# A transformer layer's schedule on eight cores: a norm and a residual by subtile, a weight split and a weight rounding moved

## The chip, the cores and the metric

One Trainium2 chip; the program runs on all 8 cores, and each core computes one of the eight sequences by itself. The metric is device time, in microseconds (us), of the slowest core. Engines: PE (TensorE, matrix products into the eight PSUM banks), DVE (VectorE), ACT (ScalarE), POOL (GpSimd), SP (SyncE, which here only issues DMAs). Each engine runs its own list in order; they meet by semaphores.

## The reference, cut to what matters

```python
# x: (8, 1024, 256); 16 heads of 16; 16 experts of 256, top 8
x = x + layernorm(attention(layernorm(x)))       # causal softmax, then the projection W2, b2
h = layernorm(x)
scores = sigmoid(h @ gate_w.T); inds = top_k(scores + expert_bias, 8)
combine = picked scores / their sum * 2.826
y = sum over experts e of combine[e] * ((silu(h @ w_gate[e].T) * (h @ w_up[e].T)) @ w_down[e].T)
y = y + shared expert(h)
x = x + layernorm(y)
```

## The kernel before, in words

A core's 1024 tokens are two tiles of 512 (t = 0, 1), a tile is four subtiles of 128 (s = 0 to 3). Each product in full precision is three products of rounded parts (`three_products`, L281): hi by hi, hi by lo, lo by hi. So weights and activations are split: ACT or DVE rounds (the hi part), DVE or POOL subtracts (the lo part).

The attention runs in eight halves, n = 0 to 7, four heads by one tile of queries each (`HALVES`, L54): (0,0), (0,1), (1,0), (2,0), (3,0), (1,1), (2,1), (3,1). A half has first scores (queries by keys, for the row maxima, which DVE reduces, L958), second scores (keys by queries, whose exponentials ACT takes, L1087), values (PE, L1295, once per block of keys), and then a chain to its normalised output: collect (ACT, L1103), gather of the sums (a DMA that POOL issues, L700), inverse (DVE, L849), parts (POOL, three casts and two subtractions, L690 and L693), part_rows (three DMAs by SP, L614), norm (a product that spreads the inverses over the rows, PE, L1218), scale (DVE, L853), halves (ACT, L1073), low (POOL, L704).

The order of all this is made by a planner, `attention_schedule` (L133). Its clock is the score unit: every first score, second score or other piece of work that takes banks (`unit`, L168) is one tick. Everything else is put on a list with a due tick (`at`, L181) and enters the order when its tick comes. `WAY` (L152) holds the distances, counted from the norm of half 4 (`FIRST_TILE`), of tile 0's way to the experts: projection of four subtiles, moments (DVE, L309), root (POOL), znorm (ACT, four subtiles in one go, L344), residual (DVE, four additions L824 and four statistics L827, overlapped), x1norm (POOL: root L333, shift L336, four subtiles L351), transpose (PE, L1139), round, route and so on. `NEXT` (L128) holds what follows what. Every engine walks through the same list `ATTENTION` and does its own steps in that order, so a step stands behind all the earlier steps of its engine, and PE stands at a step until its inputs are there.

Around it stand:

- `SPLITS` (L162): the first four experts' weights (w = 0 to 3) are split by DVE during the attention, in three pieces each (`split`, L836: a cast L841, then a subtraction L843): w = 0 after the last values of half 2, w = 1 after half 5, w = 2 and 3 after half 6. A split takes the place of keys in `k_stack` that are no longer needed, and waits for its load.
- Two staging buffers hold loaded weights (`w_stage`). SP loads expert 0 (stage 0) after the negate step of half 1 (L630, L631), expert 1 (stage 1) after that of half 4, and expert w + 2 into the buffer that w leaves, once w is split (L636 to L639).
- Stage 1 also carries the projection's and the router's weights W2 and gate (L625, L626). ACT rounds them at the step maxima of half 1 (L1094 to L1098), and DVE subtracts at the step negate of half 2 (L973 to L976). ACT issues, behind its rounding, two of the DMAs that place the row maxima of half 1 (L1092).
- SP loads the stacked heads of the last group, 12 DMAs, in `load_stacks(3)` (L582) just ahead of expert 0's load.

After the attention come the experts (`experts_schedule`, L239): per tile and expert products, gate, down and accumulation.

```python
    SPLITS = {2: (0,), FIRST_TILE + 1: (1,), FIRST_TILE + 2: (2, 3)}
                    at(3 + 4 * (3 * i + a), "split", w, a)
```

## Time and profile before

| | |
|---|---|
| time, median of 3 runs | 524.48 us (523.75 to 525.21) |
| the profiled execution, its own time | 525.97 us |
| its span on the slowest core (core 1) | 524.1 us |
| spans of the eight cores | 518.3 to 524.1 us |
| busy, share of the span | PE 94%, PEld 74%, DVE 68%, ACT 38%, POOL 36% |
| granted TensorE clock, mean of core 1 | 0.981 |
| attention ends, experts begin (core 1) | 216.3 us after the start |

The page is of core 1. A busy share is an average: PE is busy nearly all the time over the experts, which are three fifths of the span, while in the attention its share falls in some stretches. A product's end is modelled, so a PE that is called busy may still be held up by a little. A wait is given with what ended it. The clock has two levels, 2.4 GHz (1.0) and 1.2 GHz (0.5); a mean between them says which part of a stretch lay at the lower one.

### The profile page before, as it was taken

To read this page: it belongs to the slowest core of one execution; us is meant where nothing else is said; L and a number is where in the kernel's file an instruction comes from. 1 tells how busy PE (TensorE), PEld (TensorE's weight loads), DVE (VectorE), ACT (ScalarE), POOL (GpSimd) and SP (SyncE) were. 2 spreads that over 40 slices of the span, in tenths; PEclk is the share of its full clock that TensorE was granted. 3 is DMA by queue.
4 is the path that set the end of the run, shared out by engine and by line. 5 is a ranking of instruction groups with operands and counts; after the bars stand their busy time and mean duration, and the time that the engine had idled before them with its cause. 6 is when DMAs were issued, how large, how long until landed. Compare 5 with 4: busy or idle time off the path is not lost.

```text
span 524.1 us, 7724 instructions; the slowest of 8 cores (518.3 to 524.1 us)
## 1 busy us (share of the span) xinstructions
PE 492.8 (94%) x2890; PEld 387.2 (74%) x2890; DVE 357.5 (68%) x731; ACT 201.1 (38%) x366; POOL 190.5 (36%) x219
## 2 busy tenths in 40 slices
PE   6898978998999799999999999999999999999993
PEld 3777754765657354688788888888888888888883
DVE  3688973589975955177768666575766666675776
ACT  3541246554562578433232323223222323232233
POOL 8983011343330422204009855423552255410013
PEclk9898989999999899999999999999999999999997
DMA  7266753022000012100001130011101110000002
GB/s 202 100 158 204 144 113 95 4 63 64 4 3 1 13 52 63 62 1 1 2 1 61 61 120 23 38 62 60 60 3 60 61 60 1 1 1 1 0 1 80
DMA packets 15100, 27.57 MB, mean 53 GB/s; under 512 B 5868, under 2 KB 8568, under 8 KB 15064
## 3 DMA queue, kind: packets, MB, share of 16 engines
q1 hardware_dynamic: 13704, 26.87, 17.3%
q0 software_dynamic: 1152, 0.20, 0.5%
q8 instruction: 23, 0.38, 0.3%
q14 instruction: 13, 0.11, 0.1%
q10 hardware_dynamic: 208, 0.02, 0.0%
HBM read 21.53 MB, written 5.24 MB: 51 GB/s over the span
## 4 chain that ended last, share of the span: by engine, by line
PE 80%; DVE 8%; DMA 5%; ACT 2%; issue 2%; SPq 2%; POOL 1%; ACTq 0%; POOLq 0%; DVEq 0%
PE banks L288 59%; PE banks L1193 11%; PE banks L1295 6%; DVE max L958 3%; PE banks L1197 2%; DMA x<-in_x 2%; DMA sums<-attn_raw 1%; DMA w_stage<-in_gate 1%; PE banks L1166 1%; ACT probs L1087 1%; SPq L599 1%; DMA qk_scratch<-qk_lo 1%; PE banks L1139 0%; PE banks L1218 0%; DVE qk_lo L773 0%
## 5 line engine op out<-in xcount | busy, mean ns | idle before, releaser
L288 PE MATMUL banks<-xT_hi,k_stack 128*128 128x512 f32 x544 | 176.7, 396 | 0.9 <-issue 0.8
L288 PEld LDWEIGHTS banks<-xT_hi,k_stack 128*128 128x128 f32 x544 | 102.3, 188 | 24.7 <-issue 1.6
L958 DVE TENSOR_REDUCE max<-banks 128x1 f32<-128x512 f32 (+3 forms) x160 | 93.1, 628 | 25.8 <-PE banks L1197 16.0
L288 PE MATMUL banks<-xT_lo,k_stack 128*128 128x512 f32 x272 | 107.5, 395 | 0.0
L1087 ACT ACTIVATE probs<-banks 128x512 f32<-128x512 f32 (+2 forms) x160 | 82.1, 559 | 64.3 <-PE banks L1197 47.9
L288 PEld LDWEIGHTS banks<-k_stack 128*128 128x128 f32 x816 | 101.9, 190 | 4.3 <-DVE k_stack L866 0.9
L288 PE MATMUL banks<-k_stack 128*128 128x256 f32 x816 | 103.2, 283 | 0.8 <-DVE k_stack L866 0.7
L1111 ACT ACTIVATE probs<-banks 128x512 f32<-128x512 f32 x68 | 40.7, 598 | 162.7 <-PE banks L288 162.6
L860 DVE SCALAR_TENSOR_TENSOR probs<-probs,banks 128x512 f32<-128x512 f32 x68 | 46.7, 687 | 78.1 <-ACT probs L1111 78.1
L713 POOL TENSOR_TENSOR k_stack<-w_stage,one 128x512 fp32r<-128x512 f32 x39 | 45.0, 1155 | 114.4 <-PE banks L288 114.4
L1193 PE MATMUL banks<-q_stack,k_stack 128*128 128x512 f32 (+2 forms) x192 | 65.1, 391 | 3.2 <-DVE max L958 3.2
L1193 PE MATMUL banks<-k_stack,q_stack 128*128 128x512 f32 (+2 forms) x192 | 63.4, 384 | 3.8 <-ACT probs L1087 2.9
L288 PEld LDWEIGHTS banks<-xT_lo,k_stack 128*128 128x128 f32 x272 | 51.2, 188 | 10.8
L1193 PEld LDWEIGHTS banks<-q_stack,k_stack 128*128 128x128 f32 x192 | 33.8, 192 | 33.0 <-DVE max L958 12.0
L1115 ACT ACTIVATE k_stack<-probs 128x512 fp32r<-128x512 f32 x68 | 42.7, 628 | 35.6 <-DVE probs L862 33.4
L891 DVE SCALAR_TENSOR_TENSOR probs<-banks,combine,probs 128x256 f32<-128x256 f32 x128 | 53.2, 476 | 2.7 <-PE banks L288 2.7
L717 POOL TENSOR_TENSOR k_stack<-w_stage,k_stack 128x512 fp32r<-128x512 f32 x39 | 50.8, 1302 | 3.0
L866 DVE TENSOR_TENSOR k_stack<-probs,k_stack 128x512 fp32r<-128x512 f32 x68 | 49.0, 722 | 3.0
L862 DVE SCALAR_TENSOR_TENSOR probs<-probs,banks 128x512 f32<-128x512 f32 x68 | 46.7, 687 | 2.3
L1193 PEld LDWEIGHTS banks<-k_stack,q_stack 128*128 128x128 f32 x192 | 35.0, 198 | 13.9 <-ACT probs L1087 4.6
L1295 PE MATMUL banks<-probs,v 128*32 128x512 f32 (+3 forms) x384 | 41.7, 507 | 3.2 <-ACT probs L1087 2.0
L552 POOL DMA_DIRECT2D q_stack<-neg_max x28 | 15.1, 543 | 59.9 <-DVE neg_max L947 59.9
(121 smaller groups left out, 448.0 us busy)
## 6 DMA issues: line engine op xcount, KB each, us to landing
w_stage<-in_w SPq DMA_DIRECT2D x17, 768.0 KB, 4.4
qk_scratch<-qk_hi SPq DMA_DIRECT2D x8, 256.0 KB, 2.3
qk_scratch<-qk_lo SPq DMA_DIRECT2D x8, 256.0 KB, 3.0
q_stack<-qk_scratch SPq DMA_DIRECT2D x12, 128.0 KB, 2.9
k_stack<-qk_scratch SPq DMA_DIRECT2D x6, 256.0 KB, 5.8
out<-x SPq DMA_DIRECT2D x4, 256.0 KB, 2.2
w_stage<-in_w SPq DMA_DIRECT2D x2, 384.0 KB, 9.3
w_stage<-in_place SPq DMA_DIRECT2D x1, 768.0 KB, 10.9
```

Of the source, the lines that this page charges most:

```text
L288: last = pe.matmul(out, a(c), b(c), start=(c == 0 and n == 0), stop=(c == chunks - 1 and n == 2))
L713: pool.tensor_tensor(wh[:, r, a].rearrange("p c n -> p (c n)"), es_[w % STAGES][:, a].rearrange("p c n -> p (c n)"), one[:].broadcast_to(( ...
L717: pool.tensor_tensor(wl[:, r, a], es_[w % STAGES][:, a], wh[:, r, a].bitcast(F32), ALU.subtract).then_inc(s_el, 1)
L860: dve.scalar_tensor_tensor(v[:, k], th[:, k], 1.0, ps_g[:, k], ALU.add, ALU.mult).then_inc(s_g, 1)
L862: dve.scalar_tensor_tensor(h[:, r, k], v[:, k], 0.5, ps_u[:, k], ALU.mult, ALU.mult).then_inc(s_h, 1)
L866: dve.tensor_tensor(hl[:, r, k], h[:, r, k], hh[:, r, k].bitcast(F32), ALU.subtract).then_inc(s_hl, 1)
L891: dve.scalar_tensor_tensor(y[:, t, s], ps_y(n)[:, s], combine[:, t, s, w - 1:w], y[:, t, s], ALU.mult, ALU.add).then_inc(s_acc, 1)
L958: dve.tensor_reduce(m[:, par[0]:par[-1] + 1, pr, i % SUB], heads(step, par, 0, seen(n, i, part)), AX.X, ALU.max).then_inc(s_mx, 1)
L1087: act.activation(pt[:, key % PROBS, 2 * pr + par[0]:2 * pr + par[-1] + 1, 0:w], heads(step, par, wide - w, wide), ACT.Exp, scale=float(DH) ...
L1115: act.activation(hh[:, n % 2, k], h[:, n % 2, k], ACT.Copy).then_inc(s_hh, 1)
L1193: last = pe.matmul(heads(step, pars, 0, wide)[:, i], lhs(par), rhs(par), start=i == 0, stop=mask_at is None and par == pars[-1])
L1295: last = pe.matmul(po[hd * SLOT:(hd + 1) * SLOT, TILE - w:TILE], vs[:, j, col:col + SLOT], pt[:, key % PROBS, hd, 0:w], start=j == 0, stop ...
```

## The change

The planner's `WAY` lists znorm and residual four times, once for each subtile: znorm at 26, 27, 28, 29 (was one step at 26) and residual at 32, 35, 38, 41 (was one step at 33). The later steps go from 49, 51, 56, 58, 60, 62 to 56, 58, 63, 65, 67, 69 (transpose, round, route, tanh, by_token, choose). A new `follows` gives x1norm only behind the last residual piece. In a residual piece the addition and the statistics of one subtile stand behind each other; the last piece also joins the statistics. Tile 1 does the same steps in a row. The split of w = 1 goes from half 5 to half 6, ahead of w = 2 and 3, and pieces are three ticks apart from 2 on (was four from 3 on), w = 0 included. ACT's rounding of W2 and gate goes from maxima of half 1 to maxima of half 3, DVE's subtraction from negate of half 2 to negate of half 4; SP's load of expert 0 goes from negate of half 1 to negate of half 3, and waits for the first gather of sums.

```diff
--- before.py
+++ after.py
@@ -127,7 +127,16 @@
 
 NEXT = {"collect": ("gather", 2), "inverse": ("parts", 3), "parts": ("part_rows", 4), "maxima": ("negate", 1),
         "norm": ("scale", 2), "scale": ("halves", 2), "halves": ("low", 2), "moments": ("root", 2),
-        "residual": ("x1norm", 3), "round": ("round_rest", 2)}
+        "round": ("round_rest", 2)}
+
+
+def follows(kind, *args):
+
+    if kind == "residual":
+        return ("x1norm", 3, args[0]) if args[1] == SUB - 1 else None
+    return (*NEXT[kind], *args) if kind in NEXT else None
+
+
 
 
 def attention_schedule():
@@ -149,9 +158,11 @@
     TO_INVERSE, TO_NORM = 12, 30
 
 
-    WAY = [("project", 9), ("project", 12), ("project", 15), ("project", 18), ("moments", 20), ("znorm", 26),
-           ("residual", 33), ("transpose", 49), ("round", 51), ("route", 56), ("tanh", 58),
-           ("by_token", 60), ("choose", 62)]
+    WAY = [("project", 9), ("project", 12), ("project", 15), ("project", 18), ("moments", 20),
+           ("znorm", 26), ("znorm", 27), ("znorm", 28), ("znorm", 29),
+           ("residual", 32), ("residual", 35), ("residual", 38), ("residual", 41),
+           ("transpose", 56), ("round", 58), ("route", 63), ("tanh", 65), ("by_token", 67), ("choose", 69)]
+    BY_SUBTILE = ("project", "znorm", "residual")
     BANKS = {"norm": 1, "maxima": 1, "project": 2, "transpose": 2, "route": 1}
     HOLD = {"project": 20, "transpose": 6, "norm": 3, "maxima": 2}
 
@@ -159,7 +170,7 @@
                   "round_rest": "transpose", "tanh": "route", "by_token": "route", "choose": "route", "scale": "norm",
                   "negate": "maxima"}
 
-    SPLITS = {2: (0,), FIRST_TILE + 1: (1,), FIRST_TILE + 2: (2, 3)}
+    SPLITS = {2: (0,), FIRST_TILE + 2: (1, 2, 3)}
     steps, due = [], []
     users = {RING - 1: (0, "v", 0)}
     count = {}
@@ -200,13 +211,13 @@
                 at(TO_NORM, "norm", n)
             for i, w in enumerate(SPLITS.get(n, ())):
                 for a in range(3):
-                    at(3 + 4 * (3 * i + a), "split", w, a)
-        if kind in NEXT:
-            kind_, distance = NEXT[kind]
-            at(distance, kind_, *args)
+                    at(2 + 3 * (3 * i + a), "split", w, a)
+        if follows(kind, *args):
+            kind_, distance, *args_ = follows(kind, *args)
+            at(distance, kind_, *args_)
         if kind == "norm" and args[0] == FIRST_TILE:
             for i, (way, distance) in enumerate(WAY):
-                at(distance, way, 0, *([i] if way == "project" else []))
+                at(distance, way, 0, *([i - [w for w, _ in WAY].index(way)] if way in BY_SUBTILE else []))
 
     def second():
         n, j, pr, par = seconds.pop(0)
@@ -250,7 +261,8 @@
 
     last = NH - 1
     steps = [("inverse", last), *hidden(0), ("products", 1, 0), ("norm", last), ("products", 1, 1), ("hidden", 1),
-             ("down", 0), *project, ("moments", 1), ("znorm", 1), ("residual", 1), *hidden(2), ("down", 1), *hidden(3),
+             ("down", 0), *project, ("moments", 1), *(("znorm", 1, s) for s in range(SUB)),
+             *(("residual", 1, s) for s in range(SUB)), *hidden(2), ("down", 1), *hidden(3),
              ("transpose", 1), ("round", 1), ("down", 2), ("route", 1), ("tanh", 1), ("down", 3), ("by_token", 1),
              *hidden(4), ("choose", 1)]
     for n in range(4, len(order)):
@@ -263,8 +275,9 @@
     follow = []
     for step in steps:
         follow.append(step)
-        while follow[-1][0] in NEXT:
-            follow.append((NEXT[follow[-1][0]][0], *step[1:]))
+        while follows(*follow[-1]):
+            kind, _, *args = follows(*follow[-1])
+            follow.append((kind, *args))
     return order, [Step(*step, bank=RING - 1) for step in follow]
 
 
@@ -627,6 +640,8 @@
                     if step.kind == "negate" and step.args[0] == 1:
                         rows_placed(sp, 1)
                         load_stacks(3)
+                    if step.kind == "negate" and step.args[0] == 3:
+                        sp.wait_ge(s_sum, 16)
                         sp.wait_ge(s_set, 5)
                         load_expert(0)
                     if step.kind == "negate" and step.args[0] == 4:
@@ -817,15 +832,13 @@
                 def z_moments(t, z):
                     n_z.moments(dve, t, lambda s: z[:, s], lambda s: dve.wait_ge(s_z, SUB * t + with_bank(s)))
 
-                def residual(t):
-                    for s in range(SUB + 1):
-                        if s < SUB:
-                            dve.wait_ge(n_z.done, SUB * t + s + 1)
-                            dve.tensor_tensor(x[:, t, s], x[:, t, s], xn[:, s], ALU.add).then_inc(s_x1, 1)
-                        if s > 0:
-                            dve.wait_ge(s_x1, SUB * t + s)
-                            dve.bn_stats(n_x1.st[:, t, s - 1], x[:, t, s - 1]).then_inc(n_x1.stats, 1)
-                    n_x1.join(dve, t)
+                def residual(t, s):
+                    dve.wait_ge(n_z.done, SUB * t + s + 1)
+                    dve.tensor_tensor(x[:, t, s], x[:, t, s], xn[:, s], ALU.add).then_inc(s_x1, 1)
+                    dve.wait_ge(s_x1, SUB * t + s + 1)
+                    dve.bn_stats(n_x1.st[:, t, s], x[:, t, s]).then_inc(n_x1.stats, 1)
+                    if s == SUB - 1:
+                        n_x1.join(dve, t)
 
                 def split_x1(t, x1T):
                     for c in range(KC):
@@ -926,7 +939,7 @@
                     if step.kind == "moments":
                         z_moments(t, ps_z(step))
                     if step.kind == "residual":
-                        residual(t)
+                        residual(*step.args)
                     if step.kind == "round_rest":
                         split_x1(t, ps_t(step))
                     if step.kind == "choose":
@@ -970,7 +983,7 @@
                         negate(bank_of["maxima", step.args[0]], step.args[0])
                     if step.kind == "negate" and step.args[0] >= ROWS_BY_TWO:
                         n, = step.args
-                        if n == 2:
+                        if n == 4:
                             dve.wait_ge(s_w2h, 2)
                             dve.tensor_tensor(w2[1], w2s, w2[0].bitcast(F32), ALU.subtract).then_inc(s_w2l, 1)
                             dve.tensor_tensor(wr[1], gs, wr[0].bitcast(F32), ALU.subtract).then_inc(s_w2l, 1)
@@ -1057,8 +1070,11 @@
 
                     t = step.args[0]
                     if step.kind == "znorm":
+                        t, s = step.args
                         after(act, s_route, ROUTE_STEPS * t)
-                        n_z.apply(act, t, lambda s: ps_z(step)[:, s], lambda s: xn[:, s])
+                        act.wait_ge(n_z.shift, t + 1)
+                        act.activation(xn[:, s], ps_z(step)[:, s], ACT.Identity, bias=n_z.sh[:, t, s:s + 1],
+                                       scale=n_z.rs[:, t, s:s + 1]).then_inc(n_z.done, 1)
                     if step.kind == "round":
                         for c in range(KC):
                             act.wait_ge(s_x1T, KC * t + c + 1)
@@ -1091,7 +1107,7 @@
                         round_qk(step.args[0], ps[:, step.bank])
                     if step.kind == "negate" and step.args[0] < ROWS_BY_TWO:
                         place_maxima(act, step.args[0], (0,), s_row_a[step.args[0]])
-                    if step.kind == "maxima" and step.args[0] == 1:
+                    if step.kind == "maxima" and step.args[0] == 3:
                         act.wait_ge(s_w2, 32)
                         act.wait_ge(s_v, NBLK // 2)
                         act.activation(w2[0], w2s, ACT.Copy).then_inc(s_w2h, 1)
```

## Rows read from the trace of the kernel before

**Rows 1.** The cores: span and mean granted clock of two of the eight.
```profile
core 1: 524.1 us, clock 0.981
...
core 4: 521.0 us, clock 0.984
```

**Rows 2.** Stretches of core 1: length, busy (count) of each engine, PEclk, DMA, GB/s.
```profile
58.00:75.00 17.00, 14.37 (x87) 10.92 (x89) 13.33 (x27) 4.89 (x10) 1.03 (x2) 0.90 0.69 135
...
90.00:110.00 20.00, 19.95 (x156) 13.44 (x155) 11.77 (x23) 12.01 (x25) 5.15 (x11) 1.00 0.04 4
...
110.00:130.00 20.00, 18.43 (x125) 12.56 (x122) 19.39 (x36) 10.02 (x22) 8.28 (x18) 1.00 0.27 82
...
170.00:180.00 10.00, 7.21 (x40) 3.81 (x38) 9.82 (x28) 6.94 (x15) 3.42 (x6) 1.00 0.03 3
```

**Rows 3.** Timeline, PE, core 1: start, us, work, [idle before <-what ended it].
```profile
69.35 0.50 PE L1193 MATMUL banks<-k_stack,q_stack 128*128 128x512 f32 x1 [2.11 <-ACT probs L1087]
...
87.00 0.74 PE L1193 MATMUL banks<-q_stack,k_stack 128*128 128x512 f32 x2 [1.34 <-DVE max L958]
```

**Rows 4.** Waits of PE on core 4 between 58 and 90.
```profile
PE banks L1193 <- DVE max L958: 1.1, 1, 1.1
```

**Rows 5.** Timeline, ACT, core 1.
```profile
67.64 1.06 ACT L1097 ACTIVATE w_hi<-w_stage 128x1024 fp32r<-128x1024 f32 x1 [5.40 <-DMA w_stage<-in_gate]
```

**Rows 6.** Timeline, DVE, core 1.
```profile
75.17 1.23 DVE L975 TENSOR_TENSOR w_lo<-w_stage,w_hi 128x1024 fp32r<-128x1024 f32 x1
...
86.28 0.25 DVE L849 RECIPROCAL inverse<-sums 128x16 f32<-128x16 f32 x1 [5.41 <-DMA sums<-attn_raw]
```

**Rows 7.** The eight gathers of sums, core 1: time from issue to landing.
```profile
DMA to landing us min/median/max: 2.1/2.9/6.9
```

**Rows 8.** Groups of DVE instructions from 168 to 182, core 1.
```profile
L958 DVE TENSOR_REDUCE max<-banks 128x1 f32<-128x512 f32 (+2 forms) x11 | 6.6, 635 | 0.0
...
L843 DVE TENSOR_TENSOR k_stack<-w_stage,k_stack 128x512 fp32r<-128x512 f32 x3 | 2.3, 768 | 0.1
...
L824 DVE TENSOR_TENSOR x<-x,normed 128x256 f32<-128x256 f32 x4 | 1.6, 415 | 0.0
...
L841 DVE CAST k_stack<-w_stage 128x512 fp32r<-128x512 f32 x3 | 1.4, 464 | 0.0
```

**Rows 9.** Timeline, PE, core 1, from half 6's first values to half 5's norm.
```profile
174.82 1.07 PE L1295 MATMUL banks<-probs,v 128*32 128x512 f32 x8 [0.41 <-ACT probs L1087]
...
177.82 0.50 PE L1193 MATMUL banks<-q_stack,k_stack 128*128 128x512 f32 x1 [0.81 <-DVE max L958]
...
179.35 0.50 PE L1193 MATMUL banks<-q_stack,k_stack 128*128 128x512 f32 x1 [0.80 <-DVE max L958]
...
180.01 1.91 PE L1295 MATMUL banks<-probs,v 128*32 128x512 f32 x8
...
187.66 0.39 PE L288 MATMUL banks<-xT_hi,w_hi 128*16 128x512 f32 x1
...
189.49 0.39 PE L1218 MATMUL banks<-inverse_by_head,spread 12*128 12x512 bf16 x1
```

**Rows 10.** Timeline, POOL, core 1: tile 0's second norm, then half 5's inverse parts.
```profile
177.40 1.04 POOL L333 TENSOR_TENSOR norm_x_rstd<-norm_x_shift,minus_half 128x4 f32<-128x4 f32 x1 [2.51 <-DVE norm_x_neg_mean L325]
...
178.99 2.76 POOL L351 TENSOR_SCALAR normed<-x,norm_x_rstd,norm_x_shift 128x256 f32<-128x256 f32 x4
...
183.26 0.20 POOL L690 CAST inverse_parts<-inverse 128x16 bf16<-128x16 f32 x1
```

**Rows 11.** Timeline, SP's queue and PE, core 2.
```profile
82.92 1.89 SPq L614 DMA_DIRECT2D inverse_by_head<-inverse_parts  x3
...
86.41 0.37 PE L1218 MATMUL banks<-inverse_by_head,spread 12*128 12x512 bf16 x1 [0.15 <-DMA inverse_by_head<-inverse_parts]
```

**Rows 12.** Timeline, DVE, core 1, end of attention; then landings of the weight loads.
```profile
215.54 0.69 DVE L853 TENSOR_TENSOR attn_raw<-attn_raw,banks 128x512 f32<-128x512 f32 x1 [8.44 <-PE banks L1218]
...
DMA to landing us min/median/max: 4.0/4.6/10.9
```
## The prediction

> **What bounds the kernel now.** I read the spans of the cores first: the slowest, core 1, takes 524.1 us, core 4 takes 521.0 [rows 1], so a wait that only core 1 has is worth what brings it down to the others. Then the stretches. In the experts, three fifths of the span, PE has nothing to gain from this change, which touches the attention. There PE falls below full in a few places: 14.37 of 17.0 us at 58 to 75 with a mean clock of 0.90, 18.43 of 20.0 at 110 to 130, where DVE is busy for 19.39, and 7.21 of 10.0 at 170 to 180, where DVE is busy for 9.82 [rows 2]. From 90 to 110 PE is the bound (19.95 of 20.0). Third, the timeline, to see which wait ends last in each place.
>
> **Part A, the weights' rounding and expert 0's load leave the start.** On core 1 PE waits 2.11 us at 69.35 for an exponential [rows 3]. ACT was late with it because its rounding of W2 stood for 5.40 us waiting for the gate weights' load and then took 1.06 [rows 5]. The change moves that step behind maxima of half 3, when the load has long landed. The 2.11 us go. Behind that wait the clock fell: a mean of 0.90 over 17.0 us is 3.4 us at 1.2 GHz, 1.7 us of full-speed work. What such a dip costs is bounded below by one group of rows: the same eight value products took 1.91 us at the lower clock and 1.07 at the higher [rows 9], so 0.84 at least and 1.7 at most. I take 1.1, nearer the group, as PE isn't the limit all the time. ACT's two DMAs that place half 1's maxima stood behind the rounding; they leave earlier, and SP's twelve stack loads behind them.
>
> The second wait is 1.34 us at 87.00, for DVE [rows 3], and DVE was standing 5.41 us for the gather of half 0's sums [rows 6]. That gather took 6.9 us where the eight have a median of 2.9 and a minimum of 2.1 [rows 7]: it is issued beside the stack loads and expert 0's load. Now that load is queued only after the gather has landed, and DVE's 1.23 us subtraction at 75.17 [rows 6], which stood ahead of the gather's negate on POOL's way, is gone. I let the 1.34 go, because DVE may still stand some 4 us (5.41 less 1.34) before PE notices. What hides expert 0's load afterwards is time: it is queued ahead of half 3's place in the order, its split comes only after half 2's values, and a load lands in 4.0 to 10.9 [rows 12].
>
> The rule that speaks against this term: by the Trainium skill (DMA: Bandwidth & Descriptors, section on queues, rings and completion order) each DMA engine takes turns, packet by packet, between the queues that have work, so a small gather on POOL's queue should not stand behind a big load on SP's. By the rule this wait would not come from the load and would stay. The 6.9 against 2.9 speaks for the load; the rule's case is the third rival.
>
> Core 1 gains 2.11 + 1.1 + 1.34 = 4.55, down to 519.6. Core 4 has no wait for ACT there, only 1.1 for DVE [rows 4]: down to 519.9. It is then the slowest, so part A is worth 524.1 - 519.9 = 4.2.
>
> **Part B, the same rounding where it lands.** ACT's 1.06 falls into 90 to 110, where ACT is busy for 12.0 of 20.0 and PE is the bound [rows 2]: between 0 and 1.06, and as PE has banks in hand I take 0.2. DVE's subtraction lands at negate of half 4, at the start of the stretch in which DVE is the bound: it idles 0.61 us in 110 to 130 [rows 2]. So 1.23 and a short second one cost between 0.6 and 1.4; I take 1.1. Behind it on DVE stands the negate, behind that on POOL four placing DMAs and the gather of half 2; these have room, as the maxima are needed some thirty ticks later and DVE itself comes later to the inverse. SP's load of expert 1 waits with them, and is needed far later. The closer spacing of the first expert's three pieces changes no sum.
>
> **Part C, tile 0's way.** DVE loses three split pieces in 168 to 182, 3 x (0.46 + 0.77) = 3.7 us [rows 8]. The four additions and statistics, 0.42 each, stay, but a piece now waits for its own addition: four of some 0.8 us against 2.7 us overlapped, +0.4. The two waits for DVE, 0.81 at 177.82 and 0.80 at 179.35 [rows 9], go: the reductions that they need now stand ahead of two residual pieces, not behind them. The wait of 0.41 at 174.82 is for ACT, whose four znorms and exponentials add up to the same, and stays.
>
> So PE would come 1.6 us and a dip (1.7) earlier to the scores of tick 298. Before, route began there at 187.66 [rows 9]. Now two second scores and the maxima stand between there and half 5's norm, some 0.9 by the rows (0.50 each is a modelled length, starts are closer). PE is at the norm at 187.66 - 1.6 - 1.7 + 0.9 = 185.3 (all in the time of before).
>
> **What is late next** is that norm's input. Its parts stand on POOL behind x1norm. Before, x1norm began at 177.40 and ended at 181.75, 4.35 us, and the parts ended at 183.46 [rows 10]; PE came at 189.49 and waited for nothing. Now the last residual piece stands behind four more reductions, 4 x 0.55 = 2.2 (0.635 less overlap, rows 8), has one split piece less ahead of it (-1.1), loses 0.4 of overlap and finds the first of those scores some 0.4 late. x1norm starts 1.9 later: 179.3, ends 183.7. The parts take 1.3: 185.0. From SP's first of three DMAs to the product it takes 3.49 on core 2, where PE did wait for them [rows 11]: 188.5. PE stands for 3.2 us. Transposes fit, as x1norm's four subtiles are done by 183.7.
>
> At that point before had done route, some 1.35 us (1.83 less a score), and one score fewer, 0.4: 189.49 - 188.5 - 1.35 + 0.4 = 0.0. Nothing gained, and after such a wait I expect the clock to fall once more, as it did after 2.11 and after 0.81 and 0.80: 1.1 lost. I take 1.1; the ends are -3.2 (no wait, no dip) and +3.
>
> **Part D, the second expert's split at the end.** DVE idles 8.44 us ahead of half 6's scale [rows 12]; three pieces of 1.23 fit. Expert 3's load is now issued only after them, and has the 3.7 us of expert 2's split to land in: 0.9 short at the median of 4.6, well within the 4.7 left. At 10.9 the scale would be 2.5 late; its result is first needed by tile 1's projection, behind several expert products. Experts 4 and 5 are loaded some 3.7 us later and are split only after expert 0's last use. SP's three inverse rows of half 6 now stand right behind expert 4's load; PE gets to that norm some 8 us later, more than 3.49. Cost 0; if that cover went, up to 2.
>
> **Sum.** Core 4: 521.0 - 1.1 + 0.2 + 1.1 + 1.1 = 522.3; core 1 is just below. Against the profiled execution, 524.1 - 522.3 = 1.8, so 525.97 would become 524.2. The median of the runs is 1.49 lower. If that is the same on all cores, the 1.8 hold: 522.7. If only a core like core 1 is faster there, the others cap the gain at 522.6 - 522.3 = 0.3: 524.2. I take 523.4, between them: 0.2% less, which is no difference that a measurement of this kernel can tell (about 0.3%, 1.6 us: 522.9 to 526.1).
>
> **Rivals.** First, the freed DVE time carries through: the last residual piece is done early enough for POOL, and PE waits at half 5's norm for half of the 3.2 or less, with no dip. For it: DVE is 9.82 of 10.0 busy there. Against it: POOL's 4.35 and the 3.49 are not changed. Time 523.4 - 1.6 - 1.1 = 520.7, without any wait 519.1. Chance 0.24.
>
> Second, slower: ACT's znorms, put between exponentials, make PE wait 0.41 not once but at each of four scores ahead of tick 283, and the clock falls there: 1.2 + 1.7 = 2.9, which the residual's last piece, x1norm and the norm hand on one to one. Time 526.3. It decides if the join of the statistics comes over 2.9 us later than my 179.3. Against it: ACT has the same work. Chance 0.13.
>
> Third, the change doesn't do for the gather what it seems to: the stack loads alone keep it as late as before, and the 1.1 on core 4 stay. Time 524.5, chance 0.12.
>
> **How the numbers follow.** My forecast has 0.51; its own range is 522.2 to 525.0, by part B's and the median's bounds. Its lower end, 0.12, is faster by over 0.3%. Faster 0.24 + 0.12 = 0.36; slower 0.13; same 0.51. The range 520.4 to 525.9 leaves out the first rival without a wait (0.10) and most of the second (0.10).
>
> **What would show it.** Right: no wait for the gate weights on ACT and none of over 0.3 us on PE at half 1's end; the gather of half 0 in under 4 us; no splits between 168 and 182; a wait of 2 to 4 us on PE ahead of half 5's L1218, with POOL's x1norm directly ahead of the parts. Wrong: PE at that product without a wait, or a new wait on DVE for expert 3's load that reaches PE.

## The result and the profile after

The changed kernel takes 527.1 us (median of 7 runs) against 524.48 for the kernel before. The ratio is 1.0055, with a 95% interval of 1.0036 to 1.0075: slower by half a per cent, where the forecast was 523.4, a little less than before. One of the seven runs, 573.96 us, fell in a slow state in which the cores of one die show a granted clock of 0.81 to 0.84; such runs are left out of every ratio and, from here on, of every time.

The profiled execution took 526.18 us, its slowest core 524.4. Before, one core stood out [rows 1]; now the spans lie between 519.7 and 524.4, and no core is below the 518.3 that the fastest had before. (The fast end went up while the slow end stayed.) Four of the cores, after:

```profile
core 1: 520.6 us, clock 0.988
...
core 4: 521.9 us, clock 0.988
core 5: 519.7 us, clock 0.991
...
core 7: 524.4 us, clock 0.984
```

One profiled execution is a sample. Over the runs taken here the mean span of a core rose from 520.3 us (25 runs) to 522.8 (6 runs), and its mean granted clock fell from 0.990 to 0.987. The slowest core lies 2.6 us above the mean in the one and 2.7 in the other, so what costs time is common to the cores.

Where the time went is read stage by stage. In the changed kernel's numbering the score products are at L1209 (were L1193), the norm product at L1234 (L1218), the values at L1311 (L1295), DVE's maxima at L971 (L958). The stretches of core 1, after (columns as in rows 2):

```profile
58.00:75.00 17.00, 15.63 (x107) 10.95 (x107) 13.51 (x29) 7.08 (x14) 3.81 (x7) 1.00 0.72 160
90.00:110.00 20.00, 19.33 (x138) 12.79 (x138) 14.96 (x28) 10.88 (x22) 6.63 (x14) 1.00 0.05 5
110.00:130.00 20.00, 17.01 (x115) 11.54 (x116) 18.11 (x36) 8.99 (x18) 6.51 (x16) 1.00 0.26 81
170.00:180.00 10.00, 9.70 (x58) 5.53 (x58) 8.56 (x24) 6.70 (x14) 4.37 (x11) 1.00 0.03 3
180.00:190.00 10.00, 6.90 (x35) 3.73 (x39) 2.06 (x4) 4.89 (x11) 3.43 (x5) 0.83 0.03 3
```

Against [rows 2], PE is busier at 58 to 75 (15.63 for 14.37, clock 1.00 for 0.90) and at 170 to 180 (9.70 for 7.21). It is less busy at 110 to 130 (17.01 for 18.43), and the hole has moved to 180 to 190: 6.90 of 10, at a mean clock of 0.83. In that hole DVE is busy for 2.06, so it isn't the bound there. Before, PE was busy through that stretch of core 1, at the same mean clock:

```profile
180.00:190.00 10.00, 9.92 (x50) 4.99 (x49) 7.88 (x15) 5.58 (x11) 2.77 (x8) 0.83 0.26 80
```

**The start** does what was foreseen, but for one number. ACT no longer waits for the gate weights, both waits of [rows 3] are gone on every core, and the gather of half 0's sums, the longest of the eight on core 1, lands sooner (6.9 in [rows 7]):

```profile
DMA to landing us min/median/max: 2.1/3.1/4.5
```

Over the eight cores that gather takes 4.5 to 6.1 us, against 5.1 to 7.0 before. The prediction had it under 4, and it is so on no core, but PE no longer waits behind it.

**At 109 to 113** PE waits three times on core 1, first for DVE's maxima, then for ACT. DVE's timeline shows why: the moved subtraction (L988) and the first expert's split pieces (L854, L856), closer together now, stand among the reductions. (Before, PE waited there 0.46 for ACT and 0.22 for DVE.)

```profile
109.10 0.50 PE L1209 MATMUL banks<-k_stack,q_stack 128*128 128x512 f32 x1 [0.27 <-DVE max L971]
...
110.76 0.51 PE L1209 MATMUL banks<-k_stack,q_stack 128*128 128x256 f32 x2 [0.92 <-DVE max L971]
...
112.84 0.53 PE L1311 MATMUL banks<-probs,v 128*32 128x384 f32 x4 [0.74 <-ACT probs L1103]
```

```profile
102.47 1.22 DVE L988 TENSOR_TENSOR w_lo<-w_stage,w_hi 128x1024 fp32r<-128x1024 f32 x1
103.61 0.18 DVE L989 TENSOR_TENSOR w_lo<-w_stage,w_hi 128x32 fp32r<-128x32 f32 x1
...
105.75 0.40 DVE L854 CAST k_stack<-w_stage 128x512 fp32r<-128x512 f32 x1
106.19 0.69 DVE L856 TENSOR_TENSOR k_stack<-w_stage,k_stack 128x512 fp32r<-128x512 f32 x1
106.80 0.42 DVE L971 TENSOR_REDUCE max<-banks 128x2 f32<-128x256 f32 x1
107.13 0.59 DVE L854 CAST k_stack<-w_stage 128x512 fp32r<-128x512 f32 x1
```

**At half 5's norm product** PE stands for 2.88 us, where it waited for nothing before [rows 9]. POOL's timeline (core 1), SP's queue and PE's timeline give the chain: x1norm holds POOL until 178.07, the parts follow, SP sends them at 179.41, PE has them at 182.62.

```profile
174.53 1.04 POOL L346 TENSOR_TENSOR norm_x_rstd<-norm_x_shift,minus_half 128x4 f32<-128x4 f32 x1 [4.56 <-DVE norm_x_neg_mean L338]
...
175.96 2.17 POOL L364 TENSOR_SCALAR normed<-x,norm_x_rstd,norm_x_shift 128x256 f32<-128x256 f32 x4
178.07 0.19 POOL L705 CAST inverse_parts<-inverse 128x16 bf16<-128x16 f32 x1
```

```profile
179.41 1.73 SPq L627 DMA_DIRECT2D inverse_by_head<-inverse_parts  x3
```

```profile
182.62 0.37 PE L1234 MATMUL banks<-inverse_by_head,spread 12*128 12x512 bf16 x1 [2.88 <-DMA inverse_by_head<-inverse_parts]
```

The wait is 2.9 to 3.0 us on all eight cores, and on all eight the clock falls to 1.2 GHz within two microseconds of its end. Before, a fall lay in that part of the attention on six cores, ahead of the product and not behind it.

**In the experts** there is one new wait on every core, in tile 1's way; PE's timeline on core 1:

```profile
241.94 0.47 PE L301 MATMUL banks<-xT_hi,k_stack 128*128 128x512 f32 x1 [0.50 <-DVE probs L875]
```

### The profile page after: what moved, and what is told of

The parts are those of the page before. It is cut to its first block, busy times and chain, and to the rows that moved or that the text cites. A ratio compares the mean times of both kernels' runs of the same rounds, so it can differ in the third digit from the quotient of the medians.

```text
span 524.4 us, 7727 instructions; the slowest of 8 cores (519.7 to 524.4 us)
## 1 busy us (share of the span) xinstructions
PE 492.5 (94%) x2890; PEld 387.0 (74%) x2890; DVE 357.9 (68%) x731; ACT 201.1 (38%) x366; POOL 188.9 (36%) x219
## 4 chain that ended last, share of the span: by engine, by line
PE 77%; DVE 12%; ACT 4%; issue 2%; DMA 2%; POOL 1%; SPq 1%; ACTq 0%; POOLq 0%; DVEq 0%
PE banks L301 58%; PE banks L1209 10%; PE banks L1311 6%; DVE max L971 6%; DMA w_stage<-in_w 2%; ACT probs L1103 2%; PE banks L1213 2%; PE banks L1182 1%; ACT normed L1076 0%; PE banks L1234 0%; POOL normed L364 0%; DVE norm_x_stats L839 0%; DVE qk_lo L788 0%; DVE probs L875 0%; DVE probs L873 0%
## 5 line engine op out<-in xcount | busy, mean ns | idle before, releaser
L971 DVE TENSOR_REDUCE max<-banks 128x1 f32<-128x512 f32 (+3 forms) x160 | 92.8, 627 | 27.8 <-PE banks L1213 15.3
L1209 PE MATMUL banks<-k_stack,q_stack 128*128 128x512 f32 (+2 forms) x192 | 62.6, 380 | 2.8 <-DVE max L971 1.2
L1209 PE MATMUL banks<-q_stack,k_stack 128*128 128x512 f32 (+2 forms) x192 | 64.8, 390 | 0.2
L1209 PEld LDWEIGHTS banks<-q_stack,k_stack 128*128 128x128 f32 x192 | 33.9, 192 | 29.7 <-ACT probs L1103 10.7
L1311 PE MATMUL banks<-probs,v 128*32 128x512 f32 (+3 forms) x384 | 42.2, 513 | 3.8 <-ACT probs L1103 2.5
L1209 PEld LDWEIGHTS banks<-k_stack,q_stack 128*128 128x128 f32 x192 | 34.2, 193 | 13.2 <-DVE max L971 4.6
```

What stands on the lines that cost most here:

```text
L971: dve.tensor_reduce(m[:, par[0]:par[-1] + 1, pr, i % SUB], heads(step, par, 0, seen(n, i, part)), AX.X, ALU.max).then_inc(s_mx, 1)
L1209: last = pe.matmul(heads(step, pars, 0, wide)[:, i], lhs(par), rhs(par), start=i == 0, stop=mask_at is None and par == pars[-1])
L1311: last = pe.matmul(po[hd * SLOT:(hd + 1) * SLOT, TILE - w:TILE], vs[:, j, col:col + SLOT], pt[:, key % PROBS, hd, 0:w], start=j == 0, stop ...
```

## The experiments

Lengths below are between starts of PE's products in the timelines (norm products, first expert product), as means over the eight cores of a profiled execution, in us. Norm 2 to norm 4 takes 27.5 in every kernel. The last column counts the cores whose clock fell between 100 and 200. Each ratio is to runs of the kernel before that were taken beside that kernel; their medians lie between 524.1 and 524.7, so two times of the table can differ by 0.6 us for that alone. The diffs are cut to lines that were changed.

| kernel | time | ratio to before [95%] | start to norm 0 | norm 0 to 2 | norm 4 to experts | experts to end | falls |
|---|---|---|---|---|---|---|---|
| before | 524.48 | 1 | 87.95 | 32.46 | 64.78 | 307.82 | 6 |
| after | 527.05 | 1.0055 [1.0036, 1.0075] | 85.23 | 34.93 | 66.14 | 308.20 | 8 |
| e1_norm5_late | 521.54 | 0.9935 [0.9917, 0.9953] | 85.28 | 34.54 | 61.84 | 308.17 | 0 |
| e2_sub_early | 525.09 | 1.0002 [0.9988, 1.0015] | 85.65 | 33.42 | 66.19 | 308.20 | 6 |
| e3_weights_only | 523.11 | 0.9969 [0.9955, 0.9984] | 85.48 | 33.87 | 64.37 | 307.82 | 3 |
| e4_splits_only | 523.25 | 0.9969 [0.9951, 0.9986] | 88.02 | 33.14 | 62.63 | 307.85 | 0 |
| e5_all_four | 517.28 | 0.9869 [0.9851, 0.9888] | 85.58 | 32.87 | 61.10 | 307.78 | 0 |
| e6_parts_first | 521.37 | 0.9945 [0.9927, 0.9963] | 85.55 | 34.55 | 62.27 | 308.25 | 0 |
| e7_spacing_tile1 | 524.83 | 1.0012 [0.9999, 1.0024] | 86.13 | 34.06 | 66.28 | 307.78 | 7 |
| e8_load_only | 523.01 | 0.9979 [0.9965, 0.9994] | 87.50 | 32.53 | 64.38 | 307.79 | 3 |
| e9_no_way | 522.34 | 0.9963 [0.9950, 0.9976] | 86.16 | 34.73 | 62.62 | 307.80 | 1 |
| e10_rounding_only | 524.14 | 0.9997 [0.9981, 1.0013] | 87.23 | 33.99 | 64.25 | 307.83 | 2 |
| e11_mended_no_way | 520.26 | 0.9923 [0.9909, 0.9938] | 85.48 | 32.81 | 62.62 | 307.82 | 0 |
| e12_way_only | 529.01 | 1.0089 [1.0062, 1.0116] | 87.92 | 32.62 | 67.24 | 308.16 | 6 |

The start varies by chance from execution to execution and core to core (it took 82.7 to 91.8 us on the cores of these executions); the other stages repeat within 0.1 us where the clock doesn't fall and no wait differs.

### Half 5's norm product later (e1_norm5_late)

```diff
-                at(TO_NORM, "norm", n)
+                at(TO_NORM + (8 if n == FIRST_TILE + 1 else 0), "norm", n)
```

> The changed kernel with one number altered: the norm product of half 5 comes 8 score units later; all its inputs are made in the same order as before. Theory (the loss is the wait of 2.9 us ahead of that product, on all eight cores, because the inverse parts of half 5 stand on POOL behind the second norm of tile 0): PE waits under 0.5 us there, the half-clock window that follows it near 185 goes or moves, experts begin 3 to 4 us earlier than in the changed kernel, time 527.1 - 2.9 - 0.5 = 523.7, between 522.5 and 524.5. Rival (that time isn't lost, PE would stand a moment later for the maxima or the route): PE waits 2 us or more elsewhere between 180 and 200 and the time stays 526 to 528.

Time 521.54, below the range: the wait is gone, and so is the clock's fall, on all eight cores. Norm 4 to the experts is 4.3 us shorter (66.14 to 61.84), though a smaller new wait has come in; PE's waits on core 1 between 165 and 217:

```profile
PE banks L1311 <- ACT attn_raw L1119: 1.4, 1, 1.4
PE banks L301 <- issue: 0.8, 1, 0.8
```

Half 6's values now wait 1.4 for ACT's collect, where it was 0.6. The rival falls: the 2.9 us were lost, not moved.

### POOL's order alone (e6_parts_first)

```diff
-        return ("x1norm", 3, args[0]) if args[1] == SUB - 1 else None
+        return ("x1norm", 4, args[0]) if args[1] == SUB - 1 else None
```

> The changed kernel with one number altered: x1norm of tile 0 one unit later, so that on POOL it stands behind half 5's inverse parts, not ahead of them; the lists of the other engines are the same. Theory (the norm product waits because its parts stand behind x1norm's 3.5 us): the parts begin by 176 and not 179.3 (core 4), PE waits under 0.6 us at the norm product of half 5; x1norm ends some 1.6 us later, and PE waits 1.2 to 1.6 us for it at tile 0's transposes; time 527.1 - 2.6 + 1.4 = 525.9, or 524.4 where the half-clock window behind the wait goes too. Rival (the three DMAs from the parts to the product are late by themselves): PE still waits 2 to 3 us at the norm product, time 527 to 528.5.

Nothing but POOL's list differs. The parts now begin as soon as the inverse is there, ahead of x1norm (POOL, core 1):

```profile
177.16 0.19 POOL L705 CAST inverse_parts<-inverse 128x16 bf16<-128x16 f32 x1 [4.69 <-DVE inverse L862]
...
178.41 1.04 POOL L346 TENSOR_TENSOR norm_x_rstd<-norm_x_shift,minus_half 128x4 f32<-128x4 f32 x1
```

```profile
180.79 1.71 PE L1155 MATMUL banks<-ident,normed 128*128 128x128 f32 x8
...
182.84 0.38 PE L1234 MATMUL banks<-inverse_by_head,spread 12*128 12x512 bf16 x1
```

PE comes to the norm product without a wait, on all eight cores. So x1norm's place on POOL was the cause of the wait. Its price was half of what was expected: x1norm ends later, but the eight transposes follow it subtile by subtile and stretch only from 1.03 to 1.71 us. So the time, 521.37, beats the expected 524.4 to 525.9, and the clock falls on no core.

### Which part loses (e9_no_way, e12_way_only, e4_splits_only, e3_weights_only)

Without the way, against the changed kernel (and znorm and residual one step each again, as in the kernel before):

```diff
-           ("znorm", 26), ("znorm", 27), ("znorm", 28), ("znorm", 29),
-           ("residual", 32), ("residual", 35), ("residual", 38), ("residual", 41),
-           ("transpose", 56), ("round", 58), ("route", 63), ("tanh", 65), ("by_token", 67), ("choose", 69)]
+           ("znorm", 26), ("residual", 33), ("transpose", 49), ("round", 51), ("route", 56), ("tanh", 58),
+           ("by_token", 60), ("choose", 62)]
```

> The changed kernel without tile 0's way by subtile: znorm and residual are one step each again, with the distances of before; the weights' part and the move of expert 1's split stay. Theory (the way by subtile is the part that loses, the other two gain together): no wait over 0.3 us ahead of half 5's norm product, norm 4 to the first expert product 62.6 us (66.1 in the changed kernel), time 521.5 to 523, say 522.3. Rival (the weights' part and the moved split collide, and the way only shows it): 524.5 or more.

522.34, as the theory had it: the weights' part and the moved split together gain 0.37%. Norm 4 to the experts is 62.62 for 66.14, so the way by subtile, as built, costs 3.5 us there.

The way alone: the changed kernel with the split distances, splits, load and rounding of before. Some of the lines, against the changed kernel:

```diff
-    SPLITS = {2: (0,), FIRST_TILE + 2: (1, 2, 3)}
+    SPLITS = {2: (0,), FIRST_TILE + 1: (1,), FIRST_TILE + 2: (2, 3)}
-                    if step.kind == "negate" and step.args[0] == 3:
-                        sp.wait_ge(s_sum, 16)
```

> The kernel before with tile 0's way by subtile alone; weights and splits as before, so three split pieces stand among the four residual pieces on DVE. Theory (x1norm comes later still, and the parts of half 5 with it): the wait ahead of half 5's norm product is 4 us or more, norm 4 to the first expert product takes 67 to 69 us, time 527 to 530. Rival (the wait comes from the move of the splits): the wait is under 2 us, time under 525.5.

529.01, and 67.24 us from norm 4 to the experts: time and stage as expected, but not the size of the wait. PE stands 2.9 us at that product on the two cores whose clock hasn't fallen, 1.3 to 1.5 on four and hardly on two, where it comes later itself. On core 4:

```profile
PE banks L1232 <- DMA inverse_by_head<-inverse_parts: 2.9, 1, 2.9
PE banks L1207 <- DVE max L969: 2.0, 2, 1.4
```

The two waits for DVE [rows 9] are still there and larger. The way by subtile loses by itself; the move of the splits is not what made the norm wait.

The move of the splits alone:

```diff
-    SPLITS = {2: (0,), FIRST_TILE + 1: (1,), FIRST_TILE + 2: (2, 3)}
+    SPLITS = {2: (0,), FIRST_TILE + 2: (1, 2, 3)}
-                    at(3 + 4 * (3 * i + a), "split", w, a)
+                    at(2 + 3 * (3 * i + a), "split", w, a)
```

> The kernel before with the move of expert 1's split to the end of the attention alone (and pieces three units apart). Theory (DVE is given 3.7 us back at 168 to 182, and the norm product of half 5 keeps its slack, because the residual stays one step and x1norm comes no later): PE's two waits of 0.8 us for DVE at 177 and 179 go or halve, no wait over 0.3 us ahead of the norm of half 5, time 524.5 - 1.6 = 522.9, between 522.0 and 523.8. Rival (the two waits come from the residual itself, not from the splits): 524.2 to 525.

523.25, inside the range. One of the two 0.8 us waits went, the other stayed, and the clock no longer fell there: 62.63 for 64.78. It would have been more, but the closer spacing shows at norm 0 to 2: 33.14 for 32.46, by a wait of 0.7 for DVE's maxima.

The weights' part alone:

```diff
+                    if step.kind == "negate" and step.args[0] == 3:
+                        sp.wait_ge(s_sum, 16)
-                        if n == 2:
+                        if n == 4:
-                    if step.kind == "maxima" and step.args[0] == 1:
+                    if step.kind == "maxima" and step.args[0] == 3:
```

> The kernel before with the weights' part of the change alone: rounding at the maxima of half 3 and the negate of half 4, expert 0's load after the first gather of sums; tile 0's way and the splits as before. Theory (this part gains 0.8 to 3.2 us at 58 to 95 and gives back 1.5 at 110 to 115, and the loss is in tile 0's way): time 523.5 to 524.8, PE's waits at 58 to 95 at 1.6 us on all cores, no wait ahead of the norm product of half 5. Rival (this part is the loss, through half-clock windows that its new waits at 110 to 115 bring): 525.5 to 527.

523.11, a little better than expected. Norm 0 to 2 costs 1.41 (33.87), with no closer spacing here.

### The weights' part taken apart (e8_load_only, e10_rounding_only)

The first of the diff's three edits above alone, then the other two alone.

> The kernel before with expert 0's load alone moved to the negate of half 3, behind the first gather of sums; rounding, splits and tile 0's way as before. Theory (that load made the first gather late): the gather lands in under 4 us, PE has no wait of over 0.3 us for DVE's maxima between 76 and 90, the stretch from the third half's maxima to norm 0 takes 15.2 us and not 16.3, while PE's wait for ACT near 67 stays; time 524.5 - 1.1 = 523.4. Rival (DMA engines take turns between the queues, and the stack loads or the other rounding hold the gather): it lands in 5 us or more, time 524.2 to 525.

> The kernel before with the rounding and subtraction of the projection weights at their new places, expert 0's load left at the negate of half 1. Theory (load and rounding each take away one wait of the start): PE's wait for ACT near 67 goes, the first gather still lands in over 6 us and PE still waits 0.3 to 1.3 us for DVE near 82 to 86, norm 0 to norm 2 takes 33.8 us (32.45 before), time 524.3 - 1.1 + 1.3 = 524.5, between 523.7 and 525.3. Rival (the rounding alone frees the gather too): it lands in under 5 us, time 523.5 or less.

523.01 and 524.14, both as the theory had them in the main. With the load moved, half 0's gather lands in 2.1 to 4.5 us, over 4 on two cores, and PE's wait for DVE is gone on all eight. With the rounding moved it lands in 6.8 to 8.7 us, and PE waits 0.6 to 1.6 us for DVE on five cores and 0.2 at most on three. The sums' landings on core 1, load moved, then rounding moved (the 4.0 is half 2's gather; half 0's took 2.2 there):

```profile
DMA to landing us min/median/max: 2.1/2.3/4.0
```

```profile
DMA to landing us min/median/max: 2.1/2.6/7.9
```

Each of the two edits takes one wait of the start away. The load's move gains 0.21%, the rounding's nothing, as norm 0 to 2 takes back 1.5 us.

### What the rounding's new place costs (e2_sub_early, e7_spacing_tile1)

```diff
-                        if n == 4:
+                    if step.kind == "collect" and step.args[0] == 1:
                             dve.wait_ge(s_w2h, 2)
```

> The changed kernel with DVE's subtraction of the projection weights some 10 us earlier, at the collect of half 1, where DVE idles; the rounding on ACT, the loads and tile 0's way are left alone. Theory (the rounding's new place costs PE 1.5 us at 110 to 115, and on some cores a half-clock window behind that): PE's waits between 95 and 165 fall from 4.1 to 2.6 us, no half-clock window between 105 and 125 on any core, time 525.3, between 524.6 and 526. Rival (what holds DVE there is the closer spacing of the first expert's three split pieces, three units apart and not four): the waits stay over 3.5 us and the time is 526.5 to 527.5.

525.09. Norm 0 to 2 falls to 33.42, and no core's clock fell between 100 and 125. But 1.0 us over before is left: PE's waits between 95 and 165 went from 4.1 to 3.6, not 2.6. They are also 3.6 with the closer spacing alone, which costs 0.68 of that length (e4_splits_only); the other 0.3 lies in no wait. So the rival held for the waits, though the time that it gave, 526.5 or more, did not come.

```diff
-                    at(2 + 3 * (3 * i + a), "split", w, a)
+                    at(3 + 4 * (3 * i + a) if n == 2 else 2 + 3 * (3 * i + a), "split", w, a)
-                    dve.bn_stats(n_x1.st[:, t, s], x[:, t, s]).then_inc(n_x1.stats, 1)
+                    for u in range(s if t == 0 else max(s - 1, 0), s + 1 if t == 0 or s == SUB - 1 else s):
+                        dve.wait_ge(s_x1, SUB * t + u + 1)
+                        dve.bn_stats(n_x1.st[:, t, u], x[:, t, u]).then_inc(n_x1.stats, 1)
```

> The changed kernel with expert 0's split pieces at the distances of before (four units, from three on) and with tile 1's additions and statistics overlapped as before; all else is left. The two lie in different stages, so one run tells both. Theory (closer pieces fill DVE where it is the bound, and tile 1's loss of overlap makes PE wait 0.5 us in the experts): norm 0 to norm 2 takes 33.9 and not 34.55 us, the 0.5 us wait near 242 goes, time 527.1 - 0.7 - 0.4 = 526.0, between 525.3 and 526.6. Rival (the subtraction alone makes DVE late at 105 to 113, the spacing only says where it shows): norm 0 to norm 2 stays at 34.3 to 34.6, time 526.7.

524.83, better than the range. The wait in the experts is gone (307.78 for 308.20). Norm 0 to 2 is 33.8 to 34.0 on five cores; on the other three a new wait of some 0.6 at norm 2 itself keeps it at 34.4 to 34.5.

### All four mended (e5_all_four, e11_mended_no_way)

Against the changed kernel: the edits of the last diff, the subtraction at the collect, and half 5's norm product 5 units later instead of 8.

> The changed kernel with four things mended: half 5's norm product five units later (eight in the first try, which left PE 1.41 us late at half 6's collect), DVE's subtraction of the projection weights at the collect of half 1, expert 0's split pieces four units apart as before, tile 1's additions and statistics overlapped as before. Theory (the four losses are separate and add up): against the first try 0.7 for the spacing, 1.1 for the subtraction, 0.4 for tile 1, 1.4 for the collect, 3.6 in all: 521.54 - 3.6 = 517.9, between 517 and 519.5, no half-clock window between 100 and 200. Rival (one engine, DVE or POOL, is behind all of them, and the time moves to the next wait): 520 to 522, with a wait of over 1 us on PE between 100 and 210.

517.28: 1.3% under the kernel before, the best of all here. By the ratios that is 3.5 us better than e1_norm5_late, for 3.6 expected. The stages show 2.8 of it: 1.67 for the spacing and the subtraction (1.8 expected), 0.39 for tile 1 (0.4), and for the collect only 0.74 (1.4). So the losses add up roughly, though not in each term. The hole of 180 to 190 is closed (core 1):

```profile
180.00:190.00 10.00, 10.00 (x74) 5.37 (x71) 5.66 (x25) 7.45 (x17) 2.85 (x4) 1.00 0.03 5
```

The last one takes the way by subtile out of the mended kernel, as in e9_no_way, and puts the norm product back:

```diff
-                at(TO_NORM + (5 if n == FIRST_TILE + 1 else 0), "norm", n)
+                at(TO_NORM, "norm", n)
```

> The mended kernel (517.28 us) without tile 0's way by subtile: one znorm and one residual with the distances of before, half 5's norm product at its old place; weights, spacing, subtraction and splits as in the mended kernel. Theory (once the norm product doesn't wait, the way by subtile is a gain of some 1.5 us, by norm 4 to the first expert product: 61.1 in the mended kernel, 62.6 with the splits moved alone): time 518.8, between 518.1 and 519.6. Rival (the way by subtile has no worth of its own): 517.5 or less.

520.26. The stage is as expected, 62.62 for 61.10, but the time is 0.7 above the range. The mean span of a core differs by 2.0 us, 1.5 of them in this stage; the slowest core lies 2.3 above the mean here and 1.4 in e5_all_four, with four runs each, and no wait was found for that. Without the way PE waits 0.8 us for DVE's maxima in this stage, with it not at all (core 1). The norm product's place differs too and was not tried by itself; PE waits there in neither kernel. So mended, the way is a gain; as built, it was a loss.

## Why the prediction was wrong

The step that failed first is the price of part A. "It is then the slowest, so part A is worth 524.1 - 519.9 = 4.2" set the slowest core of one execution, 3.6 us above the mean of its eight, against core 4, which lay near that mean. But in each execution some core lies far out, 2.6 us above the mean before and 2.7 after, so that gap was not there to be won.

On core 4 alone the forecast's terms sum to 1.3 more (521.0 to 522.3), and core 4 took 521.9. That is luck: A was put at 1.1 and that core's start became 2.5 shorter, B at 1.3 and cost 2.0, C at 1.1 and cost 1.1, tile 1 at nothing and cost 0.2.

The forecast summed to 1.8 us less than the profiled execution. By the means of the table, the changed kernel's profiled execution lies 1.5 above: -2.7 to norm 0, +2.5 at norm 0 to 2, +1.4 from norm 4 to the experts, +0.4 behind. (The runs give 2.5 for the mean span; the profiled execution of after was a quick one.) Step by step:

- **Part A, the waits right, the size wrong.** PE's waits for ACT and for DVE went, and the load was the larger part of what held the gather. But 4.2 came from the one core that had both waits at full size and an extra fall of the clock [rows 1, 3]. ACT's wait lay on four of the eight cores (0.5 to 2.1 us), DVE's on six (0.8 to 1.3). The mean of the cores gained 2.7, or 2.3 between the nine kernels with load and rounding moved and the three with neither. By their times the single edits are worth 1.1 for the load (e8_load_only) and some 1.5 for the rounding (what e10_rounding_only gives back at norm 0 to 2), though in one execution each their starts are only 0.4 and 0.7 shorter. The row to start from was the mean of the cores, with the falls as a chance.
- **Part B, the term right, its neighbour missed.** Rounding and subtraction were put at 0.2 + 1.1 = 1.3; alone they cost 1.4. "The closer spacing of the first expert's three pieces changes no sum" failed: it is 0.7 in the same stretch, in which DVE idled for 0.61 [rows 2]. The sum of DVE's work didn't change, but when it fell did. Together they cost 2.1, and on two cores the clock fell behind the new waits: 36.1 us from norm 0 to norm 2 there, 34.55 on the other six.
- **Part C, right in place, cause and size of the wait.** It is 2.9 to 3.0 us for 3.2, on half 5's norm, with x1norm ahead of the parts; counted from norm 4's product, x1norm began 2.0 later than before (forecast: 1.9), and it took 3.6 for 4.35. The stage came out 1.4 longer (forecast: 1.1). The fall of the clock was put at 1.1, but it has no one price. From norm 4 to the experts, cores with a fall of 3.4 us take 1.0 more than those without in the kernel before and 1.5 to 1.6 more in e2_sub_early, where three others with 6.8 us take 2.7 to 2.9 more. In e12_way_only all eight cores take 67.2, with a fall or without. What the sum hid is that C was two things: the moved splits gain 2.2, the way by subtile loses 3.5 (2.5 with the splits left in place).
- **Part D, right** where it was priced: no wait for expert 3's load reaches PE. What wasn't priced at all is tile 1, told in the change as "the same steps in a row": there the lost overlap is 0.4 us of time.
- **The rivals.** The first (no wait at the norm) is what e6_parts_first and e1_norm5_late are, and its 520.7 is near their 521.4 and 521.5. The second gave nearly the right time, 526.3, by the wrong road: PE's wait for ACT at the first score of that stretch fell from 0.8 to 0.6. The third, that the stack loads alone keep the gather as late as before, fell with e8_load_only. It was right in part: in the changed kernel they are issued closer ahead of the gather, and it lands in 4.5 to 6.1 us.

So the wrong sign came from A (1.5 too much), spacing and new falls at norm 0 to 2 (1.2 too little), C (0.3) and tile 1 (0.4): 3.4, against the 3.3 between -1.8 and +1.5.

## What to carry to other kernels

When a step is made shorter on the engine that was late, ask what stands in line on the next engine: here the freed DVE let PE run up against parts that POOL held back by 3.5 us, and one place in POOL's order was worth more than the change. Price what a change does in every place that shares the code (tile 1, the first expert's pieces), and put a wait that only one core has at its mean over the cores. A part that loses may hold a gain: take the wait out before the idea.

## What the runs showed of the hardware

A small transfer on POOL's queue was slowed by big loads on SP's. Half 0's gather of 8 KB landed in 5.1 to 7.0 us before and in 2.1 to 4.5 with expert 0's load moved away (e8_load_only). With the rounding moved, SP's last stack load is issued within 1.5 us ahead of the gather, and it landed in 6.8 to 8.7 with expert 0's load left (e10_rounding_only) and in 4.5 to 6.1 without it (the changed kernel). In either pair the load cost it about 3 us.

By the Trainium skill (DMA: Bandwidth & Descriptors, section on queues, rings and completion order) an engine changes between queues packet by packet. The trace of the kernel before doesn't show that this lets the gather past the load: on all eight cores it landed 0.4 to 1.1 us after the load that was issued ahead of it, on core 1 at 86.2 for the load's 85.5. Whether the turns or something else cost the 3 us, no run here tells.

The clock's falls follow PE's waits, but not strictly. In e1, e4, e5, e6 and e11 PE's longest wait between 100 and 200 is 0.9 to 1.4 us, and no clock fell there on any of the eight cores. Behind the 2.9 us wait, or from within it, it fell on 8 of 8 in the changed kernel, 7 of 8 in e7_spacing_tile1 and 6 of 8 in e2_sub_early; the cores that kept it had the same wait. But a fall needs no long wait: in the kernel before the longest is 0.9, and the clock fell on six cores, behind waits of 0.8, 0.4, 0.8 and 0.8 within 8 us. And in e12_way_only the two cores that stood for 2.9 us are those on which it didn't fall.
